# GpSimd's program for the first stage of an adaLN + mixture-of-experts kernel: written out step by step, one copy dropped, the scatters last in each step

## The chip, the cores and the metric

One core of one Trainium2 chip. The metric is the device time of one execution in microseconds (us). Engines go by the profile's names: PE (matmul; PEld its weight loads), DVE (VectorE), ACT (ScalarE), POOL (GpSimd), SP (SyncE, which only issues DMAs here).

## The reference, cut to what matters

```python
x = x + ffn(cond(x, ids...))        # x: (2, 1024, 256), fp32

def cond(x, ...):
    h = ln(x, pw_g[pathway_ids], pw_b[pathway_ids])      # one row of a 250-row table per token
    h = ln(h, cp_g[comp], cp_b[comp]); t = ln(x, tm_g[time], tm_b[time]); s = ln(x, ms_g[scale], ms_b[scale])
    m, n, r = x + mlp_ln(state_1), x + mlp_ln(state_2), x + mlp_ln(state_3)
    w = softmax(aw)
    cat = concatenate([w[0]*h, w[1]*t, w[2]*m, w[3]*n, w[4]*r, w[5]*s])
    return mlp_ln(cat, int_W1, ..., int_g, int_be)       # 1536 -> 256 -> 256, layer norm

def ffn(x):                          # 8 experts, the best 2 for each token
    probs = softmax(x @ w_gate.T); topw, topi = top_k(probs, 2); topw /= sum(topw)
    comb = sum(one_hot(topi) * topw)
    return sum over experts e: comb[:, e] * ((silu(x @ w1[e].T) * (x @ w3[e].T)) @ w2[e].T)
```

## The kernel before, in words

The 2048 tokens are 16 tiles of 128. The kernel has two stages. The first stage computes `cond` and the routing for one tile after the other and scatters every normalized row, once for each of its two experts, with its weight and number, into regions of a buffer in HBM (`routed`). The second stage loads tiles of 128 routed rows, runs each through its expert's three products on PE, and adds the weighted result to the output with an indirect DMA (L538). It starts once all rows are scattered and the regions' ends are padded. The change touches only the first stage.

Each engine has its own program and meets the others at semaphores. In the first stage each engine runs 20 steps, n = 0 to 19, as a software pipeline: in step n it works on several tiles, each a fixed number of tiles ahead of n or behind it. `pipeline` (L82) writes steps 0 to 5 and 14 to 19 out (`HEAD`, `TAIL` = 6) and runs steps 6 to 13 as a hardware loop of 4 rounds of two steps. The work around the change, by engine and in program order:

- **POOL** (`step`, L525): `gather_pw(n+2)` (L469) copies the tile's column of `pw_ids` into the fixed tile `pw_idx` (L473), waits for that copy, and issues the indirect DMA that fetches each token's 2 KB table row into `pw` (L476). `root_a(n+1)` (L498) is a power (L481) for the layer norm of `h`. `scatter(n-4)` (L510) waits for the tile's slots, rows and numbers and issues two indirect DMAs (L517), one for each expert. `root_y(n-2)` is the power for the last layer norm, `exp_gap(n-3)` the power that gives the routing weight (`q_`).
- **DVE** (`step`, L981): `affine_a(n+1)` beside `slots(n-4)`; `gain(n)`; `bias_a(n+1)`, which waits for `root_a(n+1)`; `number_rows(n-3)` (L912), which writes into `y_rows`; then `stats_y(n-2)` beside `route(n-3)`, which waits for PE's logits; `bias_y(n-2)` (L910), which waits for `root_y(n-2)`; and in many steps the rest of a weight unit (L978).
- **ACT** (L656): `copy_gates(n)`, `copy_s1(n-2)`, `affine_y(n-3)`, `norm_x(n+2)`, the rounding of a weight unit (L653), `norm_a(n+1)`, `copy_rows(n-3)` (L623), which also writes into `y_rows`, `silu_1(n-1)`, `norm_y(n-2)` (L621).
- **PE** (L1241): `flip(n)` (L1168), `rank(n-4)`, `flip_s(n-2)`, `flip_y(n-3)` (L1212), which waits for `norm_y`, and between them the parts of `integrate(n-1)`, `project(n-2)` and `logits(n-3)`.
- **SP** (`load_tile`, L413): when PE has finished `integrate` of tile t-2, it loads tile t of the transposed x (L419) and a 1 MB piece of the expert weights (L423). After the last piece it copies x into the output in HBM, 2 MB (L429), and writes two pads (L431, L433).

`y_rows` has two buffers, by the parity of the tile. So `number_rows(i)` and `copy_rows(i)` wait until both scatters of tile i-2 have landed:

```python
def number_rows(i):                                  # DVE, L912
    if not i.is_first(2):
        dve.wait_ge(s_scat[i.parity], i.pair * (16 * K))
def load_tile(t):                                    # SP, L413
    if not t.is_first(2):
        sp.wait_ge(in_done, t.at(1, -1))
```

The functions that the diff touches:

Of the kernel before, what the change touches and what calls it, by code (L numbers as in the profile page):

```python
# [13 lines left out]
I32 = mybir.dt.int32  # L14
U32 = mybir.dt.uint32

P = 128
B, S, D = 2, 1024, 256
T = B * S
NTOK = T // P  # L20
# [61 lines left out]
def pipeline(engine, body, first, last, head, tail):  # L82


    lo, hi = first + head, last - tail
    for n in range(first, lo):
        body(Tile(n // 2, n % 2))
    with engine.Fori(lo // 2, lo // 2 + (hi - lo) // 2) as pair:
        body(Tile(pair, 0).plus(lo % 2))
        body(Tile(pair, 0).plus(lo % 2 + 1))  # L90
    for n in range(hi, last):
        body(Tile(n // 2, n % 2))


def tiles_needed(engine, n, body, last=NT):

    for t in range(LEAST, last):
        with engine.If(n > t):
            body(Tile(t // 2, t % 2))
# [15 lines left out]
def adaln_moe(nc, a, out, routed):  # L115
    with ExitStack() as ctx:
        def sb(name, shape, dt=F32):
            return ctx.enter_context(nc.sbuf_tensor(name, shape, dt))

        def sem(name):  # L120
            return ctx.enter_context(nc.semaphore(name))
# [13 lines left out]
        ln_gb = sb("ln_gb", [P, 2, DC])  # L135
        wgate = sb("wgate", [P, DC, E])
        pw_ids = sb("pw_ids", [P, NTOK], I32)
        pw_idx = [sb(f"pw_idx{p}", [P, 1], I32) for p in range(2)]
        minus_half = sb("minus_half", [P, NTOK])
        gates = sb("gates", [KR, 4 * D], BF16)  # L140
        shifts = sb("shifts", [KR, D], BF16)
# [141 lines left out]
        s_pw = [sem(f"s_pw{p}") for p in range(2)]  # L283
# [48 lines left out]
        meta_step = sem("meta_step")  # L332
        yo_done = sem("yo_done")
        s_add = sem("s_add")
        idx_done = sem("idx_done")
        s_pwid = sem("s_pwid")

        relay_s, relay_p, relay_v = sem("relay_s"), sem("relay_p"), sem("relay_v")
# [15 lines left out]
        def units_beside(t):  # L354


            if not t.is_first(BESIDE):
                return []
            first, last = (SPLIT_B + -(-(E * UNITS - SPLIT_B) * n // BESIDE) for n in (t.at(), t.at() + 1))

            assert last >= min(E, t.at() + 2) * UNITS
            return [Unit(u) for u in range(first, last)]

        def of_pool(u):

            return u.known and u.at() >= SPLIT_B and u.at() % 3 == 2
# [21 lines left out]
        def tile_count(engine):  # L388
            return engine.value_load(n_tiles[0:1, 0:1], min_val=LEAST, max_val=NT)
# [73 lines left out]
        @block.gpsimd  # L463
        def _(pool):
            nc.gpsimd.memset(minus_half[:], -0.5).then_inc(pro_p, 1)
            nc.gpsimd.memset(euler[:], float(np.e)).then_inc(pro_p, 1)
            pool.dma_start(pw_ids[:], a["pw_ids"]).then_inc(s_pwid, 16)

            def gather_pw(t):  # L469
                if not t.is_first(2):  # L470
                    pool.wait_ge(a_step, t.at(AN_, -AN_))
                    pool.sem_inc(relay_p, 1)
                nc.gpsimd.tensor_copy(pw_idx[t.parity][:], pw_ids[:, bass.ds(t.at(), 1)]).then_inc(idx_done, 1)  # L473
                pool.wait_ge(idx_done, t.at(1, 1))
                pool.sem_inc(relay_p, 1)
                nc.gpsimd.indirect_dma_start(  # L476
                    pw[:, t.parity, :], None, a["pw_tab"],
                    bass.IndirectOffsetOnAxis(ap=pw_idx[t.parity][:, 0:1], axis=0)).then_inc(s_pw[t.parity], 16)

            def power(o, base, exponent, s):  # L480
                nc.gpsimd.tensor_tensor(o, base, exponent, ALU.pow).then_inc(s, 1)  # L481

            pool.wait_ge(s_pwid, 16)
            gather_pw(Tile(0, 0))
            gather_pw(Tile(0, 1))
            pool.wait_ge(pro_p, 2)

            pool.wait_ge(pro_v, VARX)
            power(rstd_x[:, 0:FIRST], var_x[:, 0:FIRST], minus_half[:, 0:FIRST], pro_p)
            pool.wait_ge(pro_v, CVE)  # L490
            power(c_ve[:, 3:6], c_ve[:, 0:3], minus_half[0:B, 0:3], pro_p)

            pool.wait_ge(pro_a, 8)
            nc.gpsimd.tensor_tensor(w_x, w_in[:, 4:6, :], w_in[:, 6:8, :], ALU.add).then_inc(pro_p, 1)
            pool.wait_ge(pro_p, 5)
            nc.gpsimd.tensor_tensor(w_x, w_x, w_in[:, 8:10, :], ALU.add).then_inc(pro_p, 1)

            def root_a(i):  # L498
                pool.wait_ge(a_step, i.at(AN_, AN_))
                power(r_a[:], st_a[:, 8:9], minus_half[:, 0:1], ra_done)  # L500

            def root_y(i):
                pool.wait_ge(ly_step, i.at(LYN, LYN))
                power(r_y[:], st_y[:, 8:9], minus_half[:, 0:1], ry_done)

            def exp_gap(i):
                pool.wait_ge(top_step, i.at(TOPN, TOPN))
                power(q_[:], euler[:], gap[:], q_done)

            def scatter(i):  # L510

                pool.wait_ge(slot_step, i.at(SLOTN, SLOTN))
                pool.wait_ge(row_step, i.at(1, 1))
                pool.wait_ge(id_step, i.at(1, 1))
                pool.sem_inc(relay_p, 1)
                for k in range(K):
                    nc.gpsimd.indirect_dma_start(  # L517
                        routed, bass.IndirectOffsetOnAxis(ap=slot[i.parity][:, k:k + 1], axis=0),
                        y_rows[:, i.parity, k, :], None).then_inc(s_scat[i.parity], 16)

            root_a(Tile(0, 0))
            pool.wait_ge(pro_v, VARX2)
            power(rstd_x[:, FIRST:], var_x[:, FIRST:], minus_half[:, FIRST:], pro_p)

            def step(n):  # L525
                for lag, work in ((2, gather_pw), (1, root_a), (-4, scatter), (-2, root_y), (-3, exp_gap)):
                    if n.plus(lag).inside(NTOK):
                        work(n.plus(lag))

            pipeline(pool, step, 0, NTOK + 4, HEAD, TAIL)  # L530

            def add_tile(t):

                if not t.is_first(1):
                    pool.wait_ge(s_add, t.at(16))
                pool.wait_ge(yo_done, t.at(1, 1))
                pool.sem_inc(relay_p, 1)
                nc.gpsimd.indirect_dma_start(  # L538
                    out, bass.IndirectOffsetOnAxis(ap=tok[t.parity][:, 0:1], axis=0),
                    yo[:, t.parity, :], None, compute_op=ALU.add).then_inc(s_add, 16)  # L540

            def rest_of_units(units):
                for u in units:
                    if of_pool(u):
                        pool.wait_ge(split_hi, u.at(1, 1))
                        nc.gpsimd.tensor_tensor(w_lo[:, bass.ds(u.at(2 * I, I), I)], w_all[:, bass.ds(u.at(I, SHIFT * I), I)],  # L546
                                                w_hi[:, bass.ds(u.at(2 * I), I)], ALU.subtract).then_inc(split_lo_p, 1)

            def expert_step(t):
                rest_of_units(units_beside(t.plus(1)))  # L550
                add_tile(t)

            pool.wait_ge(s_out0, 32)
            rest_of_units(units_beside(Tile(0, 0)))
            pipeline(pool, expert_step, 0, LEAST, BESIDE + 1, 0)
            pool.wait_ge(plan_step, PLAN)
            tiles_needed(pool, tile_count(pool), add_tile)
# [815 lines left out]
HEAD, TAIL = 6, 6  # L1373
# [88 lines left out]
```

## Time and profile before

| | us |
|---|---|
| runs shown | 502.21, 503.89, 504.13 |
| median | 503.89 |
| span of the profiled execution | 502.6 |
| PE busy in the span | 417.5 |
| POOL busy in the span | 167.9 |

The profile is of one execution; its span runs from the first to the last instruction. No time of its own is given for it beside the span, which lies 1.3 us under the median of the runs. The first stage takes the span up to about 187 us, the second the rest.

How to read the views: in a timeline row stand the start (us), the duration (us), the engine, the line, the operation, the tiles written and read, and in brackets how long the engine was idle before it and what ended that. For an indirect DMA on POOL the duration is POOL's own work for it; "time to landing" counts from the start of the issue until its semaphore has all its counts. In a table by stretches, each engine's busy time is followed by the number of its instructions; PEclk is the granted clock of PE, 1.00 for 2.4 GHz and 0.50 for 1.2 GHz. Queue q0 carries the DMAs that POOL issues, q1 those of SP.

### The profile page before, as it was taken

The page shows a single profiled execution, that of the slowest core. Times are in us where ns is not written, and L with a number is a line of the kernel's source. Part 1 is how long each engine was busy: PE and PEld are TensorE (multiplying, and loading weights), DVE is VectorE, ACT ScalarE, POOL GpSimd, SP SyncE. Part 2 cuts the span into 40 slices and gives each one's busy share as a digit, 9 for nine tenths or more (in the row PEclk, how much of TensorE's full clock was granted, in tenths as well). Part 3 has the DMA queues.
Part 4 walks back from the last instruction along what each step waited for, and adds up shares of the span by engine and source line. Part 5 has one row for each costly group of instructions (what it writes and reads, how often), then busy time and mean ns, then how long its engine had stood idle before and what let it go on. Part 6 is the DMA issues. An engine that isn't in the chain of part 4 may idle for free.

```text
span 502.6 us, 11618 instructions
## 1 busy us (share of the span) xinstructions
PE 417.5 (83%) x3000; PEld 301.7 (60%) x3036; DVE 317.8 (63%) x971; ACT 239.3 (48%) x490; POOL 167.9 (33%) x170
## 2 busy tenths in 40 slices
PE   5162899999997406899999999999999999999942
PEld 2031687877786303566666676676766767666631
DVE  1377578888873686999975556555565555655530
ACT  2121476677664427787754343443434434344320
POOL 2032348777753521354531212112121121211211
PEclk9766699999999557999999999999999999999986
DMA  8815367677667146621212122121221212212111
GB/s 236 260 65 209 84 218 258 252 258 251 228 224 284 40 116 232 241 33 31 31 32 31 33 35 38 31 31 32 36 36 31 31 32 36 36 31 34 33 25 14
DMA packets 24174, 52.72 MB, mean 105 GB/s; under 512 B 3851, under 2 KB 18972, under 8 KB 23656
## 3 DMA queue, kind: packets, MB, share of 16 engines
q1 hardware_dynamic: 15538, 38.70, 23.2%
q0 software_dynamic: 8032, 13.15, 13.0%
q10 hardware_dynamic: 576, 0.53, 0.3%
q8 instruction: 14, 0.23, 0.2%
q14 instruction: 14, 0.11, 0.1%
HBM read 42.10 MB, written 12.36 MB: 108 GB/s over the span
## 4 chain that ended last, share of the span: by engine, by line
PE 53%; issue 12%; POOL 10%; DVE 9%; DMA 8%; SPq 3%; ACT 2%; POOLq 0%; DVEq 0%; ACTq 0%
PE bank L1272 15%; PE bank L1270 14%; PE bank L1271 13%; DMA w_all<-in_x 5%; PE bank L1307 5%; POOL routed_rows L517 4%; DMA routed_rows<-both,slot 2%; POOL both L476 2%; DVE both L1051 2%; PE bank L1279 2%; PE bank L1194 1%; DVE w_all L978 1%; POOL q_ L481 1%; POOL r_y L481 1%; POOL pw_idx L473 1%
## 5 line engine op out<-in xcount | busy, mean ns | idle before, releaser
L1270 PE MATMUL bank<-w_all,both 128*128 x576 | 176.0, 309 | 4.2 <-DVE both L1038 2.8
L1272 PE MATMUL bank<-w_all,both 128*128 x576 | 174.0, 308 | 2.0 <-issue 0.2
L1271 PE MATMUL bank<-w_all,both 128*128 x541 | 162.5, 304 | 0.0
L538 POOL DMA_INDIRECT out_rows<-both,tok x36 | 55.9, 1553 | 205.0 <-DVE both L1074 195.8
L680 ACT CAST both<-both 128x512 f16<-128x512 f32 x72 | 40.7, 565 | 78.3 <-DVE both L1046 78.3
L1270 PEld LDWEIGHTS bank<-w_all,both 128*128 128x128 f16 x576 | 56.8, 99 | 31.2 <-issue 7.1
L1272 PEld LDWEIGHTS bank<-w_all,both 128*128 128x128 bf16 x576 | 56.8, 99 | 27.5 <-issue 0.7
L1271 PEld LDWEIGHTS bank<-w_all,both 128*128 128x128 f16 x576 | 56.7, 98 | 26.0 <-issue 0.8
L1046 DVE TENSOR_TENSOR both<-both,bank 128x512 f32<-128x512 f32 x72 | 44.6, 619 | 43.5 <-PE bank L1272 40.0
L673 ACT ACTIVATE both<-bank 128x512 f32<-128x512 f32 x72 | 38.9, 540 | 47.9 <-PE bank L1272 47.9
L1051 DVE TENSOR_TENSOR both<-both 128x512 bf16<-128x512 f32 x72 | 50.3, 699 | 8.3 <-ACT both L680 8.3
L653 ACT CAST w_all<-w_all 128x896 f16<-128x896 f32 (+1 forms) x48 | 44.9, 938 | 9.9 <-DVE w_all L978 9.7
L1194 PE MATMUL bank<-w_all,both 128*128 128x256 f32 x192 | 49.0, 394 | 0.0
L1059 DVE COPY both<-bank 128x512 int32<-128x512 int32 x72 | 44.4, 617 | 6.0 <-PE bank L1307 6.0
L978 DVE TENSOR_TENSOR w_all<-w_all 128x896 bf16<-128x896 f32 (+1 forms) x38 | 42.0, 1115 | 1.9 <-ACT w_all L653 1.1
L1038 DVE TENSOR_TENSOR both<-both 128x256 bf16<-128x256 f32 x37 | 17.6, 477 | 37.5 <-ACT both L696 37.5
L1194 PEld LDWEIGHTS bank<-w_all,both 128*128 128x128 f32 x192 | 36.6, 196 | 4.8
L689 ACT ACTIVATE both<-bank,ln_gb 128x128 f32<-128x128 f32 x74 | 29.9, 453 | 19.2 <-PE bank L1279 19.2
L517 POOL DMA_INDIRECT routed_rows<-both,slot x32 | 32.1, 1003 | 17.8 <-DVE slot L971 9.8
L1307 PE MATMUL bank<-ident_h,both 128*128 128x128 f16 x252 | 25.9, 220 | 9.1 <-issue 7.3
L546 POOL TENSOR_TENSOR w_all<-w_all 128x896 bf16<-128x896 f32 x10 | 20.8, 2082 | 35.0 <-ACT w_all L653 35.0
L1307 PEld LDWEIGHTS bank<-ident_h,both 128*128 128x128 f16 x252 | 19.6, 98 | 20.2 <-issue 12.8
(155 smaller groups left out, 572.2 us busy)
## 6 DMA issues: line engine op xcount, KB each, us to landing
w_all<-in_w_exp SPq DMA_DIRECT2D x16, 1008.0 KB, 5.1
w_all<-in_w_exp SPq DMA_DIRECT2D x2, 2688.0 KB, 9.5
both<-routed_rows SPq DMA_DIRECT2D x37, 129.0 KB, 2.0
both<-in_x_t SPq DMA_DIRECT2D x16, 128.0 KB, 2.1
w_all<-in_w_in SPq DMA_DIRECT2D x1, 1536.0 KB, 17.9
w_all<-in_x SPq DMA_DIRECT2D x1, 1536.0 KB, 26.8
w_all<-in_c_w SPq DMA_DIRECT2D x1, 768.0 KB
routed_rows<-pad_rows SPq DMA_DIRECT2D x5, 129.0 KB, 3.6
```

The lines of the kernel that those rows point to most:

```text
L517: nc.gpsimd.indirect_dma_start(routed, bass.IndirectOffsetOnAxis(ap=slot[i.parity][:, k:k + 1], axis=0), y_rows[:, i.parity, k, :], None). ...
L538: nc.gpsimd.indirect_dma_start(out, bass.IndirectOffsetOnAxis(ap=tok[t.parity][:, 0:1], axis=0), yo[:, t.parity, :], None, compute_op=ALU. ...
L653: nc.scalar.copy(w_hi[:, bass.ds(u.at(2 * I), I)], w_all[:, bass.ds(u.at(I, SHIFT * I), I)]).then_inc(split_hi, 1)
L978: nc.vector.tensor_tensor(w_lo[:, bass.ds(u.at(2 * I, I), I)], w_all[:, bass.ds(u.at(I, SHIFT * I), I)], w_hi[:, bass.ds(u.at(2 * I), I)], ...
L1046: nc.vector.tensor_tensor(hh[h], sg[h], bank[2 * h + 1][:, 0:width[h]], ALU.mult).then_inc(h_done[h], 1)
L1051: nc.vector.tensor_tensor(hsp[h].bitcast(BF16)[:, n:2 * n], hh[h], hsp[h].bitcast(F16)[:, 0:n], ALU.subtract).then_inc(lo_done[h], 1)
L1059: nc.vector.tensor_copy(ht[h].bitcast(I32), bank[4 + h][:, 0:width[h]].bitcast(I32)).then_inc(ht_done[h], 1)
L1194: last = mm(o, cat[:, p, n, :], w_in[:, c, :], start=False, stop=(n == 5))
L1270: mm(o, x_hi, w(w_hi, 0), start=first, stop=False)
L1271: mm(o, x_hi, w(w_lo, 1), start=False, stop=False)
L1272: return mm(o, x_lo, w(w_hi, 0), start=False, stop=last)
L1307: last = nc.tensor.transpose(bank[4 + h][:, 0:width[h]].bitcast(dt)[:, cols], hsp[h].bitcast(dt)[:, cols], unit[:])
```

## The change

POOL's 20 steps of the first stage are all written out, with constants in place of loop registers. The index copy, its wait and the semaphore `idx_done` are gone, and the gather reads its column of `pw_ids` directly. In each step the order becomes `root_a(n+1)`, `gather_pw(n+2)`, `root_y(n-2)`, `exp_gap(n-3)`, `scatter(n-4)`.

```diff
--- before.py
+++ after.py
@@ -135,7 +135,6 @@
         ln_gb = sb("ln_gb", [P, 2, DC])
         wgate = sb("wgate", [P, DC, E])
         pw_ids = sb("pw_ids", [P, NTOK], I32)
-        pw_idx = [sb(f"pw_idx{p}", [P, 1], I32) for p in range(2)]
         minus_half = sb("minus_half", [P, NTOK])
         gates = sb("gates", [KR, 4 * D], BF16)
         shifts = sb("shifts", [KR, D], BF16)
@@ -332,7 +331,6 @@
         meta_step = sem("meta_step")
         yo_done = sem("yo_done")
         s_add = sem("s_add")
-        idx_done = sem("idx_done")
         s_pwid = sem("s_pwid")
 
         relay_s, relay_p, relay_v = sem("relay_s"), sem("relay_p"), sem("relay_v")
@@ -470,12 +468,9 @@
                 if not t.is_first(2):
                     pool.wait_ge(a_step, t.at(AN_, -AN_))
                     pool.sem_inc(relay_p, 1)
-                nc.gpsimd.tensor_copy(pw_idx[t.parity][:], pw_ids[:, bass.ds(t.at(), 1)]).then_inc(idx_done, 1)
-                pool.wait_ge(idx_done, t.at(1, 1))
-                pool.sem_inc(relay_p, 1)
                 nc.gpsimd.indirect_dma_start(
                     pw[:, t.parity, :], None, a["pw_tab"],
-                    bass.IndirectOffsetOnAxis(ap=pw_idx[t.parity][:, 0:1], axis=0)).then_inc(s_pw[t.parity], 16)
+                    bass.IndirectOffsetOnAxis(ap=pw_ids[:, t.at():t.at() + 1], axis=0)).then_inc(s_pw[t.parity], 16)
 
             def power(o, base, exponent, s):
                 nc.gpsimd.tensor_tensor(o, base, exponent, ALU.pow).then_inc(s, 1)
@@ -523,11 +518,12 @@
             power(rstd_x[:, FIRST:], var_x[:, FIRST:], minus_half[:, FIRST:], pro_p)
 
             def step(n):
-                for lag, work in ((2, gather_pw), (1, root_a), (-4, scatter), (-2, root_y), (-3, exp_gap)):
+                for lag, work in ((1, root_a), (2, gather_pw), (-2, root_y), (-3, exp_gap), (-4, scatter)):
                     if n.plus(lag).inside(NTOK):
                         work(n.plus(lag))
 
-            pipeline(pool, step, 0, NTOK + 4, HEAD, TAIL)
+            for n in range(NTOK + 4):
+                step(Tile(n // 2, n % 2))
 
             def add_tile(t):
```

## Rows read from the trace of the kernel before

**Rows 1.** Busy time by stretch: steady loop, then the stage's end
```profile
core 0: us, PE busy (x) PEld busy (x) DVE busy (x) ACT busy (x) POOL busy (x), PEclk, DMA share, GB/s
120.00:134.00 14.00, 13.39 (x87) 11.27 (x86) 11.63 (x63) 9.57 (x23) 10.91 (x15) 1.00 0.69 243
163.00:176.00 13.00, 5.92 (x25) 4.51 (x25) 8.77 (x54) 6.30 (x15) 7.18 (x9) 0.57 0.11 41
```

**Rows 2.** Timeline of POOL, two steps of the loop (start us, us, engine, line)
```profile
120.48 0.58 POOL L481 TENSOR_TENSOR r_y<-st_y,minus_half 128x1 f32<-128x1 f32 x1
...
127.99 0.96 POOL L473 COPY pw_idx<-pw_ids 128x1 int32 x1
...
129.82 1.05 POOL L476 DMA_INDIRECT both<-in_pw_tab,pw_idx  x1 [0.87 <-POOL pw_idx L473]
...
131.91 1.02 POOL L517 DMA_INDIRECT routed_rows<-both,slot  x1 [0.39 <-issue]
...
133.23 0.98 POOL L517 DMA_INDIRECT routed_rows<-both,slot  x1 [0.30 <-issue]
...
134.23 0.58 POOL L481 TENSOR_TENSOR r_y<-st_y,minus_half 128x1 f32<-128x1 f32 x1
```

**Rows 3.** Timeline of DVE beside them: the rest of a weight unit
```profile
127.81 1.09 DVE L978 TENSOR_TENSOR w_all<-w_all  x1
```

**Rows 4.** Timeline of PE in the same two steps
```profile
122.04 0.44 PE L1212 MATMUL bank<-ident,both 128*128 128x128 f32 x2 [0.61 <-ACT both L621]
...
127.32 0.60 PE L1168 MATMUL bank<-ident,both 128*128 128x128 f32 x4
...
133.93 0.60 PE L1168 MATMUL bank<-ident,both 128*128 128x128 f32 x4
```

**Rows 5.** Timeline of POOL, an unrolled step near the stage's end
```profile
144.63 0.55 POOL L481 TENSOR_TENSOR r_a<-st_a,minus_half 128x1 f32<-128x1 f32 x1 [2.86 <-DVE st_a L867]
...
145.48 1.03 POOL L517 DMA_INDIRECT routed_rows<-both,slot  x1 [0.30 <-issue]
```

**Rows 6.** One line's instructions, L517, 80 to 148 us: time to landing
```profile
DMA to landing us min/median/max: 2.5/2.6/3.6
```

**Rows 7.** Timeline of all engines, 162 to 176 us: wait's end, and last tile
```profile
162.38 0.17 DVE L915 COPY both<-small 128x2 f32<-128x2 f32 x1 [6.08 <-DMA routed_rows<-both,slot]
...
163.69 0.62 POOL L481 TENSOR_TENSOR r_y<-st_y,minus_half 128x1 f32<-128x1 f32 x1 [4.24 <-DVE st_y L904]
...
164.36 0.55 POOL L481 TENSOR_TENSOR q_<-euler,gap 128x1 f32<-128x1 f32 x1
...
171.82 0.16 DVE L915 COPY both<-small 128x2 f32<-128x2 f32 x1
...
175.15 1.35 POOL L481 TENSOR_TENSOR q_<-euler,gap 128x1 f32<-128x1 f32 x1
```

**Rows 8.** Timeline of SP: expert weight pieces, and the copy into the output
```profile
128.42 0.35 SPq L423 DMA_DIRECT2D w_all<-in_w_exp  x1
...
148.45 0.35 SPq L423 DMA_DIRECT2D w_all<-in_w_exp  x1
...
149.01 0.66 SPq L429 DMA_DIRECT2D out_rows<-in_x  x1
```

**Rows 9.** DMA queues, 129.6 to 132.0 us (queue 0 has no row)
```profile
q1 hardware_dynamic: 99, 0.80, 93.3%
```

**Rows 10.** The gather issued at 129.82: time to landing
```profile
DMA to landing us min/median/max: 4.1/4.1/4.1
```

**Rows 11.** Chain that ended last, the longest piece of the stage's end
```profile
151.92 10.44 DMA routed_rows<-both,slot
```

**Rows 12.** DMA queues, 152.3 to 158.3 us
```profile
q1 hardware_dynamic: 49, 2.06, 99.2%
q0 software_dynamic: 5, 0.02, 0.8%
```

**Rows 13.** The copy into the output (L429): time to landing
```profile
DMA to landing us min/median/max: 11.4/11.4/11.4
```

## The prediction

> **What bounds the kernel now.** The table by stretches comes first: in the steady loop PE is busy 13.39 of 14.00 us at its upper clock level, POOL 10.91, and at the end of the first stage PE only 5.92 of 13.00, at a granted clock of 0.57 [rows 1]. Busy time doesn't decide between PE and POOL, so POOL's timeline is next. Two steps take 134.23 - 120.48 = 13.75 us, 6.87 a step, and POOL goes from one instruction to the next nearly without waiting for another engine; its gaps are those ahead of its own indirect DMAs (0.87, 0.39 and 0.30 us) [rows 2]. PE, in the same time, waits 0.61 us for the normalized y of one step and nearly nothing in the other, which takes 133.93 - 127.32 = 6.61 us [rows 4]. So POOL sets the pace, and PE could go at no less than about 6.4 us a step (13.75 - 0.61, halved, and a few tenths of smaller gaps off). The most that a free POOL can give in steady state is some 0.45 us a step.
>
> Below, r(k) is the start of the power `root_y` of tile k, which POOL runs in step k+2.
>
> **The copy dropped.** In one step of the two the copy takes 0.96 us, and its wait adds 0.87: 1.83 us from 127.99 to the gather at 129.82 [rows 2]. It ends at 128.95, just behind the DVE instruction of L978, which ends at 128.90 [rows 3]: it was held for as long as that ran. POOL's own work in a step falls to power 0.85 to the DMA behind it [rows 5], gather 1.05, power 0.6, power 0.85, scatter 1.32 to the second and 0.98 for it [rows 2]: 5.65 us. POOL then has over a microsecond of slack, and the copy is worth all that the next bound leaves. What is late next?
>
> **Unrolling.** Gaps ahead of DMAs are alike in unrolled steps (power at 144.63, scatter at 145.48) [rows 5] and in the loop, so I give it 0, with 0.1 us a step either way.
>
> **The scatters moved behind both powers.** Each step's two DMAs, formerly ahead of `root_y(n-2)`, now follow `exp_gap(n-3)`. That closes a ring of waits: `number_rows(n-3)` on DVE can't write before scatter(n-5) of the step before has landed; `stats_y(n-2)` and `route(n-3)` are queued behind it; `root_y` and `exp_gap` need these; and scatter(n-4) is behind `exp_gap`. ACT's `copy_rows` waits with it, with `silu_1` and `norm_y` behind, but its 0.7 us end before the power does. Sum of the ring, if nothing holds the scatter's data:
> - landing to r: 163.69 - 162.36 = 1.33 [rows 7, 11]
> - r to `exp_gap`: 164.36 - 163.69 = 0.67 [rows 7]
> - to the first scatter 0.85 [rows 5], to the second 1.32 [rows 2], to its landing 2.6 (median) [rows 6].
>
> That is 6.77 us a step, 0.1 less than now: with this order alone the copy's gain is nearly used up.
>
> But the data will be held. SP asks for a weight piece at r(k) + 7.94 (120.48 to 128.42) [rows 2, 8], because `flip_y` of PE waits on r and the piece on PE's end of the step. In the trace, from 129.6 to 132.0 only queue 1 moves data, at 93% of the engines' time [rows 9], though the gather was issued at 129.82; that one lands after 4.1 us, at 133.92, 5.5 us after the piece was asked for [rows 10, 8]. Before the change the scatters come when the piece is nearly through (131.91 and 133.23). After it, the scatters go out 1.5 and 2.8 us after r, the piece some 0.5 us after r: both fall into its transfer. Both scatters together have about the gather's bytes, so I take 5.6 us from asking to landing. Then r(k+2) = r(k) + 7.94 + 5.6 + 1.33 = r(k) + 14.9 for two steps, against 13.75: a loss of 0.6 us a step. Ends: 13.5 (not held) and 15.8 (gather and scatters queued together, 0.9 more, the long end of [rows 6] against its median). I take 14.9, since the gather of [rows 10] is the nearest row. From r(3) to r(12) that makes four pairs and one step of 6.8, 66.4, against 9 x 6.87 = 61.9: +4.5; with the first such wait, about +0.7, r(12) is 5 us late, and so is the last piece's request (148.45 + 5.5 = 154).
>
> The gather, now behind `root_a`, goes out later in its step, but still about 3 us before `affine_a` wants it; its cover is that slack, and without it each step would lose up to 1 us.
>
> **The end of the stage.** SP issues the copy into the output 0.56 us behind the last piece [rows 8]; it lands after 11.4 us [rows 13], 12.0 after the piece's request. From 152.3 to 158.3 queue 1 has 99% and queue 0 five packets [rows 12], and scatter(11), issued at 151.92, needs 10.44 us [rows 11]: DVE stands for 6.08 us until 162.38 [rows 7]. Now scatter(10) was ahead of this traffic; after the change it goes out 1.5 and 2.8 us after r(12), which is behind the copy's issue. So the wait comes one tile earlier, and more of the ring is left behind it: landing 12.4 us after the request (between 12.0 and 162.36 - 148.45 = 13.9), 166.5; r(13) 167.8; r(14) 174.6 against 163.69; r(15) 181.4; scatter(13) lands and `number_rows(15)` runs 5.4 us later, 186.8 against 171.82; the last `exp_gap` 1.5 us on, 188.3 against 175.15 [rows 7]. That is +13.2. Two additions: PE stands still from about 160 to 168 in this case, and the stop at this place now is followed by a granted clock of 0.57 [rows 1], mostly the lower level of 1.2 GHz, at which the PE work between r(13) and r(15) takes longer than the ring (0 to 2.3 us); and a scatter whose issue falls on an L978 may be held until it ends, as the copy was [rows 2, 3] (0 to 0.6 each, three times). I add 0.8. The Trainium skill (SBUF — State Buffer, Who interferes with whom) says that a DVE instruction with two SBUF inputs, as this one, and a GpSimd instruction that reads SBUF exclude each other; if the scatter's issue counts as such, the second addition is at its upper end and the sum is near 519. The plan, the pads and the second stage follow the last tile as before, later by 14.
>
> **Sum.** 502.6 + 14.0 = 516.6 for the profiled execution; it lies 1.3 under the median of 503.89, so 517.9, rounded 518.0.
>
> **Rivals.**
> - *Held by the pieces, but not by the copy (20%).* The steady loss stays, 5 us. Scatter(10) slips in between the piece and the copy: it lands 5.6 after 154, r(13) 161; scatter(11) waits for the end of the copy, r(14) 168.3, r(15) 175.1, the last `exp_gap` 182: +7, 511. For: the scatter is ready before the piece ends. Against: of scatter(11) only five packets moved while the copy ran [rows 12].
> - *Not held at all (20%).* Rows 9 might show a late start of the gather only. Then the ring is 6.77: -2 us by r(12), the wait at the end is over when the copy into the output is, 1 to 2 us earlier than now, and then two ring steps, 13.5 us, stand where `number_rows` went from 162.38 to 171.82 in 9.4 [rows 7]; of these +4.1 the last `exp_gap`, 1.5 behind it and not 3.3, gives 1.8 back. Together about 0: 504. The trace speaks against it, since queue 1 alone fills [rows 9]. By the Trainium skill (DMA: Bandwidth & Descriptors, Queues, rings and completion order) a DMA engine goes round its queues by packets, so a scatter would not wait for a whole piece; by that rule this is the case and the time stays where it was.
> - *POOL's relief wins, on the other side (10%).* If POOL's own 6.87 us is all that holds the step and the landings stay at the short end of 2.5 [rows 6], the ring is 6.65 and PE's floor 6.4 close below: -0.3 to -0.45 a step over ten steps, the end as in the case before: 500. It decides from a landing under 2.7 us beside the weight piece.
> - *Half held (8%).* Pairs of 14.2 us: +2 and a wait at the end as in one of the first two cases: 507.
>
> **How the numbers follow.** The forecast has 42%. Slower by over 0.5% (2.5 us, about what a measurement of this kernel can tell from no change) are the forecast, the first and the last rival and a small part of the second: 0.74. Within 0.5%: most of the second, 0.13. Faster: the third and a rest, 0.13. The range begins at 502.5, which takes in the second rival, and ends at 521, the forecast with both additions at their upper ends; about 2 in 10 are outside.
>
> **What would show it.** In the changed profile: DVE's `number_rows` (L915 now) waits for the scatter's DMA in nearly every step, not once; the median landing of the scatters rises from 2.6 to over 3.5; two steps take 14.9 us; POOL waits for DVE ahead of `root_y`; PE's wait ahead of L1212 grows over 1 us; the long wait at the end is that of scatter(10), and the second stage is unchanged in length. A pair under 13.7 us, or landings of 2.6, would prove the hold wrong; a long wait at scatter(11) would make the first rival right.

## The result

The changed kernel takes 535.43 us (median of 4 runs, 535.01 to 535.75), the kernel before 503.61 on the same chip (502.21 to 504.13): 1.0623 times as long, with an interval of 1.0595 to 1.0652. That is 31.8 us slower, where +14 was forecast. The profiled execution has a span of 533.9 us against 502.6. The second stage keeps its length: from the last `exp_gap` to the end it is 533.9 - 205.68 = 328.2 us, and was 502.6 - 175.15 = 327.4. So all but 1 us was lost in the first stage.

**The profile after.** Line numbers are a few lower than before: L911 is `number_rows` (L915 before), L900 the end of `stats_y` (L904), L512 the scatter (L517), L471 the gather (L476), L476 the powers (L481), L421 the weight piece (L423), L974 the rest of a weight unit on DVE (L978).

The table of waits from 75 to 170 us comes first (engine, tile and line, releaser: us in total, times, longest). Before, the largest wait of this stretch was ACT's for PE, 15.3 us in all, and the only one for a scatter's landing on DVE was 6.1 us, once.

```profile
POOL r_y L476 <- DVE st_y L900: 32.4, 11, 5.1
DVE both L911 <- DMA routed_rows<-both,slot: 22.8, 10, 4.5
ACT both L624 <- DMA routed_rows<-both,slot: 15.4, 6, 3.8
...
PE bank L1234 <- DVE seen L942: 14.2, 5, 3.5
```

This is the ring of the forecast: DVE stands for the scatters of the tile before, POOL stands for DVE ahead of `root_y`, and the next scatters are behind that. PE stands as well, but at the rank (L1234) and not at `flip_y` (L1208, L1212 before), where one wait of 0.3 us is left.

POOL's timeline for two steps, the part that answers to [rows 2]:

```profile
126.55 0.55 POOL L476 TENSOR_TENSOR r_y<-st_y,minus_half 128x1 f32<-128x1 f32 x1 [5.09 <-DVE st_y L900]
127.32 0.55 POOL L476 TENSOR_TENSOR q_<-euler,gap 128x1 f32<-128x1 f32 x1 [0.21 <-DVE seen L942]
128.18 1.29 POOL L512 DMA_INDIRECT routed_rows<-both,slot  x1 [0.32 <-issue]
129.78 0.96 POOL L512 DMA_INDIRECT routed_rows<-both,slot  x1 [0.30 <-issue]
...
134.22 0.56 POOL L476 TENSOR_TENSOR r_y<-st_y,minus_half 128x1 f32<-128x1 f32 x1 [1.68 <-DVE st_y L900]
134.90 0.55 POOL L476 TENSOR_TENSOR q_<-euler,gap 128x1 f32<-128x1 f32 x1
135.77 1.02 POOL L512 DMA_INDIRECT routed_rows<-both,slot  x1 [0.32 <-issue]
137.09 0.96 POOL L512 DMA_INDIRECT routed_rows<-both,slot  x1 [0.30 <-issue]
...
143.90 0.56 POOL L476 TENSOR_TENSOR r_y<-st_y,minus_half 128x1 f32<-128x1 f32 x1 [4.04 <-DVE st_y L900]
```

The steps alternate: 7.67 us, in which the scatters land at once, and 9.68 us, in which they are held; 17.35 for this pair against 13.75 before [rows 2]. SP's timeline gives the weight piece of the same pair, and DVE's the two ends of `number_rows`' waits and the L974 beside the first scatter:

```profile
135.85 0.35 SPq L421 DMA_DIRECT2D w_all<-in_w_exp  x1
```

```profile
127.49 1.09 DVE L974 TENSOR_TENSOR w_all<-w_all  x1
...
132.57 0.17 DVE L911 COPY both<-small 128x2 f32 x1 [0.89 <-DMA routed_rows<-both,slot]
...
142.40 0.17 DVE L911 COPY both<-small 128x2 f32 x1 [3.51 <-DMA routed_rows<-both,slot]
```

The piece is asked for 0.08 us behind the start of the first scatter's issue. The DMA queues follow (packets, MB, share of 16 engines), first from 136.6 to 140.2 us, then queue 0 from 140.2 to 142.4; then the scatters' landing from 80 to 170 us:

```profile
q1 hardware_dynamic: 156, 1.01, 92.4%
q0 software_dynamic: 1, 0.00, 0.3%
...
q0 software_dynamic: 175, 0.52, 59.1%
```

```profile
DMA to landing us min/median/max: 2.5/3.8/6.3
```

Queue 1 moves the piece of 1.01 MB, and queue 0 moves one packet in 3.6 us, though both scatters have been issued (135.77 and 137.09); its other 175, with those of the gather issued at 138.83, go in the next 2.2 us. These two scatters land after 5.8 and 5.2 us. The median landing was 2.6 [rows 6].

What PE does in such a pair, first its timeline, then busy time and clock by stretch (columns as in [rows 1]):

```profile
127.30 0.18 PE L1234 MATMUL bank<-oh_sum,before 128*128 128x8 bf16 x1 [3.54 <-DVE seen L942]
...
128.80 1.91 PE L1187 MATMUL bank<-w_all,both 128*128 128x256 f32 x4
```

```profile
97.00:162.00 65.00, 52.91 (x305) 43.66 (x303) 39.49 (x215) 33.83 (x81) 33.58 (x42) 0.89 0.58 189
127.80:131.10 3.30, 3.15 (x11) 2.25 (x10) 3.15 (x16) 3.24 (x8) 2.65 (x4) 0.50 0.18 69
```

PE stands 3.54 us, for the one-hot sums that DVE makes behind its wait, and then runs at a granted clock of 0.50, which is 1.2 GHz: four matmuls of L1187 take 1.91 us here, and 1.03 at 136.33. In the steady loop of before the clock was 1.00 [rows 1].

The end of the stage, from the chain that ended last, and POOL's timeline:

```profile
164.61 2.89 DMA routed_rows<-both,slot
...
171.70 10.53 DMA routed_rows<-both,slot
```

```profile
183.56 0.57 POOL L476 TENSOR_TENSOR r_y<-st_y,minus_half 128x1 f32<-128x1 f32 x1 [10.89 <-DVE st_y L900]
...
205.68 1.34 POOL L476 TENSOR_TENSOR q_<-euler,gap 128x1 f32<-128x1 f32 x1 [3.28 <-DVE seen L942]
```

The 10.53 us are those of the second scatter(10), behind the copy into the output; in [rows 11] it was scatter(11) with 10.44.

### The profile page after: what moved, and what is told of

The parts are those of the page before. It is cut to its first block, busy times and chain, and to the rows that moved or that the text cites. A ratio compares the mean times of both kernels' runs of the same rounds, so it can differ in the third digit from the quotient of the medians.

```text
span 533.9 us, 11529 instructions
## 1 busy us (share of the span) xinstructions
PE 426.6 (80%) x3000; PEld 307.6 (58%) x3036; DVE 318.7 (60%) x971; ACT 240.2 (45%) x490; POOL 162.0 (30%) x154
## 4 chain that ended last, share of the span: by engine, by line
PE 52%; DMA 17%; DVE 11%; issue 9%; POOL 4%; SPq 3%; ACT 2%; DVEq 0%; POOLq 0%; ACTq 0%
PE bank L1268 14%; PE bank L1266 14%; PE bank L1267 12%; DMA routed_rows<-both,slot 8%; DMA w_all<-in_x 5%; PE bank L1303 5%; DMA both<-in_pw_tab,pw_ids 3%; POOL routed_rows L512 2%; PE bank L1187 2%; DVE both L1047 2%; PE bank L1275 1%; PE bank L1219 1%; DVE w_all L974 1%; DVE both L1042 1%; POOL r_y L476 1%
## 5 line engine op out<-in xcount | busy, mean ns | idle before, releaser
L974 DVE TENSOR_TENSOR w_all<-w_all 128x896 bf16<-128x896 f32 (+1 forms) x38 | 42.0, 1114 | 1.8 <-ACT w_all L649 0.8
L512 POOL DMA_INDIRECT routed_rows<-both,slot x32 | 33.4, 1045 | 9.6 <-issue 9.6
L1303 PEld LDWEIGHTS bank<-ident_h,both 128*128 128x128 f16 x252 | 19.6, 98 | 20.9 <-issue 13.5
## 6 DMA issues: line engine op xcount, KB each, us to landing
w_all<-in_w_in SPq DMA_DIRECT2D x1, 1536.0 KB, 18.2
```

What stands on the lines that cost most here:

```text
L512: nc.gpsimd.indirect_dma_start(routed, bass.IndirectOffsetOnAxis(ap=slot[i.parity][:, k:k + 1], axis=0), y_rows[:, i.parity, k, :], None). ...
L974: nc.vector.tensor_tensor(w_lo[:, bass.ds(u.at(2 * I, I), I)], w_all[:, bass.ds(u.at(I, SHIFT * I), I)], w_hi[:, bass.ds(u.at(2 * I), I)], ...
L1303: last = nc.tensor.transpose(bank[4 + h][:, 0:width[h]].bitcast(dt)[:, cols], hsp[h].bitcast(dt)[:, cols], unit[:])
```

## The experiments

All are one edit, or two, on the changed kernel (E2: on the one before). Ratios are to the kernel before on the same chip.

**The order alone, and all but the order (E1, E2).** Which part of the change makes the loss?

```diff
E1 (changed kernel, old order)
-((1, root_a), (2, gather_pw), (-2, root_y), (-3, exp_gap), (-4, scatter))
+((2, gather_pw), (1, root_a), (-4, scatter), (-2, root_y), (-3, exp_gap))
E2 (kernel before, new order; loop and index copy kept): the reverse
```

> The changed kernel with the order of each step put back (gather, root_a, scatter, root_y, exp_gap); written out and without the index copy, as changed. My theory: the new order alone makes the loss, and the copy and the loop's form are worth what a free POOL can give down to PE's floor, 0.3 to 0.45 us a step over some ten steps: 499 to 501 us. Rival: reading the index column directly or the longer program costs something itself: 504 us or more.

> The kernel before with only the order of each step changed; loop and index copy kept. My theory: the same ring of waits, the copy hidden in POOL's slack or at most 1 us a step on the ring: 533 to 545 us. Rival (the missing copy or the written-out program makes the loss): 504 to 510 us.

E1: 502.54 us, 0.9995 (0.9979 to 1.0011), above the 499 to 501 expected and below the rival's 504. E2: 544.19, 1.0823 (1.0795 to 1.0851), within its 533 to 545. The order alone makes the loss, and under it the copy (with the loop) costs 8.8 us, 544.19 - 535.43, where it costs next to nothing under the old one. Of these, 6.7 us are there at r(3) (95.28 against 88.59), in steps that both kernels write out, so the form of the loop is not what costs them. Without the order the copy's gain is small: the pair takes 13.4 us (111.84 to 125.25) against 13.75, and these runs can't tell the whole kernel's time from the one before. POOL, freed, now waits for DVE ahead of `root_a`, 11.7 us in this stretch.

**Which of the two moves (E6, E7).**

```diff
E6 (gather back at the head, scatter last)
+((2, gather_pw), (1, root_a), (-2, root_y), (-3, exp_gap), (-4, scatter))
E7 (gather behind root_a, scatter back ahead of root_y)
+((1, root_a), (2, gather_pw), (-4, scatter), (-2, root_y), (-3, exp_gap))
```

> The changed kernel with the gather back ahead of root_a; the scatter stays last. My theory: nearly all of the loss is the scatter's place; the gather's costs 1 to 4 us by DVE's waits for the table rows in the first steps: 529 to 535 us. Rival (the gather behind root_a is what makes the landings and waits long): under 520 us.

> The changed kernel with the scatter back ahead of both powers; the gather stays behind root_a. My theory: the ring is open, and the gather's slack covers most of it: 503 to 506 us beside 502.5 of the run with the old order. Rival (the gather's place is a large part): above 510 us.

E6: 534.54 us (526.04 to 538.34 over 6 runs), 1.0612 (1.0575 to 1.0649). The scatters' move alone makes the whole loss. Its profile is of the execution of 526.04; the other five took 533.67 to 538.34. In that one PE stands 2.60 us ahead of L1234 at 105.57 and 1.39 at 122.14, and yet the clock stays at 1.00 (columns as in [rows 1]):

```profile
97.00:162.00 65.00, 55.73 (x336) 44.03 (x334) 44.57 (x241) 36.74 (x91) 37.80 (x47) 1.00 0.62 204
```

Its four pairs from 86.82 to 153.18 take 16.6 us each.

E7: 517.76, 1.0270 (1.0225 to 1.0314), against 503 to 506 expected: this one fell. The gather's move isn't free where the scatters stay ahead of `root_y`. The table of waits of E7 on DVE doesn't name the gather at all in 75 to 170 us; its largest there is for POOL:

```profile
DVE nm_y L906 <- POOL r_y L476: 13.9, 10, 2.1
```

So the data come in time, and it is the issue that costs. POOL's timeline, first E7, then E1 at the same place:

```profile
116.38 0.55 POOL L476 TENSOR_TENSOR r_a<-st_a,minus_half 128x1 f32<-128x1 f32 x1 [1.88 <-DVE st_a L863]
117.18 1.03 POOL L471 DMA_INDIRECT both<-in_pw_tab,pw_ids  x1 [0.24 <-issue]
118.51 0.99 POOL L512 DMA_INDIRECT routed_rows<-both,slot  x1 [0.31 <-issue]
119.81 0.97 POOL L512 DMA_INDIRECT routed_rows<-both,slot  x1 [0.30 <-issue]
121.31 0.56 POOL L476 TENSOR_TENSOR r_y<-st_y,minus_half 128x1 f32<-128x1 f32 x1 [0.54 <-DVE st_y L900]
```

```profile
113.40 1.37 POOL L471 DMA_INDIRECT both<-in_pw_tab,pw_ids  x1 [0.24 <-issue]
115.85 0.57 POOL L476 TENSOR_TENSOR r_a<-st_a,minus_half 128x1 f32<-128x1 f32 x1 [1.08 <-DVE st_a L863]
116.71 1.02 POOL L512 DMA_INDIRECT routed_rows<-both,slot  x1 [0.28 <-issue]
118.03 0.97 POOL L512 DMA_INDIRECT routed_rows<-both,slot  x1 [0.30 <-issue]
119.01 0.59 POOL L476 TENSOR_TENSOR r_y<-st_y,minus_half 128x1 f32<-128x1 f32 x1
```

POOL and DVE hand work to each other twice a step: `root_y`, then `nm_y` and `affine_a` on DVE, then `root_a`. In E1 the gather is issued in the stretch from `root_y` to `root_a`, where POOL has to wait for DVE anyway (1.08 us are still left). In E7 it stands between `root_a` and `root_y`, where POOL has next to no time to spare and DVE waits for it: 1.03 + 0.31 = 1.34 us a step. Measured over four pairs: 16.0 each (88.97 to 152.94) against 13.5 in E1 (84.79 to 138.68), 1.3 a step. From r(1) to r(12) it comes to 12.4 of E7's 15 us over E1 (72.30 to 160.11 against 70.50 to 145.87).

**Which of the two waits (E3, E13, E14).** DVE's `number_rows` and ACT's `copy_rows` both wait for the scatters. They are moved behind all other work of their step:

```diff
E3 = both; E13 = DVE's alone; E14 = ACT's alone
-alive((0, gain), (1, bias_a), (-3, number_rows))
+alive((0, gain), (1, bias_a))
...
     rest_of_unit(u)
+alive((-3, number_rows))
-alive((1, norm_a), (-3, copy_rows), (-1, silu_1), (-2, norm_y))
+alive((1, norm_a), (-1, silu_1), (-2, norm_y), (-3, copy_rows))
```

> The changed kernel with number_rows(n-3) moved to the end of DVE's step and copy_rows(n-3) to the end of ACT's, so that nothing stands behind their wait for the scatters. My theory: the ring opens, the step falls to PE's 6.4 to 6.6 us, one wait for the copy into the output stays: about 504, 499 to 510 us. Rival (the loss is from scatters or gathers being late as such, whoever waits): above 525 us.

> The changed kernel with number_rows alone moved to the end of DVE's step; ACT's copy_rows stays ahead of silu_1. Theory (the wait that costs is DVE's, since st_y stands behind it and root_y waits for st_y; ACT's wait only delays silu_1 and norm_y): 511 to 518. Rival (ACT's wait takes its place, as silu_1 feeds PE and norm_y the rest): 522 to 533.

> The changed kernel with ACT's copy_rows alone moved to the end of ACT's step; DVE's number_rows stays ahead of st_y. Theory as for the DVE one: the ring through DVE stays closed, so little is gained: 530 to 536. Rival (ACT's wait is the one that stops PE and brings the half clock): 512 to 525.

E3: 511.38 us, 1.0168 (1.0147 to 1.0189). E13: 518.77, 1.0285 (1.0241 to 1.0329), 0.8 above its theory's upper end. E14: 534.67, 1.0613 (1.0549 to 1.0677), within its theory's 530 to 536. So 24 of the 32 us hang on where the engines stand for a scatter. DVE's place is worth 17 and ACT's alone nothing that can be told, but once DVE's is moved, ACT's is worth another 7 (518.77 - 511.38). E13's table of waits, 75 to 170 us:

```profile
ACT both L624 <- DMA routed_rows<-both,slot: 30.1, 11, 9.1
POOL r_y L476 <- DVE st_y L900: 19.2, 12, 3.4
```

ACT now stands for scatters twice as long as in the changed kernel and the kernel is 17 us faster: `stats_y`, which `root_y` needs, is ahead of DVE's wait. E3 is 7 above the 504 expected and 1.4 past the upper end. Its pairs are back at 13.4 to 14.7 us, and a wait of 5.17 is left in front of L911 at 162.21, for the scatters that meet the copy into the output.

**What holds the scatters (E4, E12).** E4 asks for each weight piece only when the scatters of the tile are through; E12 cuts the copy into the output into 16 pieces of 128 rows, one behind each weight piece.

```diff
E4 (SP's 16 steps written out)
+if not t.is_first(5):
+    i = t.plus(-5)
+    sp.wait_ge(s_scat[i.parity], (i.pair + 1) * (16 * K))
+    sp.sem_inc(relay_s, 1)
 sp.dma_start(w_all[...], a["w_exp"][...])...
E12 (also E8, E9 and E11)
 sp.dma_start(w_all[...], a["w_exp"][...])...
+sp.dma_start(out[bass.ds(t.at(P), P), :], a["x"][bass.ds(t.at(P), P), :]).then_inc(s_out0, 16)
-sp.dma_start(out[0:T, :], a["x"]).then_inc(s_out0, 16)
```

> The changed kernel with each weight piece asked for only after the scatter of the step before has landed (SP's program written out for it). My theory that the piece's transfer holds the scatters: landings fall from 5.2 to 6.3 us back to 2.5 to 3.2 us, two steps take 14 to 15.4 us in place of 17.4 to 19.7, and the copy into the output, now behind scatter(10), no longer holds that one: 508 to 517 us. Rival (landings are long for another reason, the gather behind them for one): landings stay over 5 us and the time over 527 us.

> The changed kernel with the output copy cut into 16 pieces of 128 rows, one behind each weight piece; all else as changed. Theory (the one long step of 14.7 at the end is scatter(10) behind the whole copy, worth about 6 over a usual step): 527 to 531. Rival (the pieces of the copy now lie in front of every scatter of the loop and lengthen the hold of each pair by about what the end gains): 533 to 538.

E4: 521.04 us, 1.0366 (1.0333 to 1.0399); pairs of 14.5 to 15.8 (14.95 from 102.00 to 116.95). From 80 to 160 us the scatters land as before the change:

```profile
DMA to landing us min/median/max: 2.5/2.7/3.6
```

So the weight piece is what held them. Its hold is worth 14 of the 32 us, 13.7 of them by r(12) (155.15 against 168.82), and what it brings on PE is in this sum: in E4 the clock is 1.00 from 80 to 170 us, so it can't be added to what E5b gives below. The forecast of 508 to 517 was too low. The piece now goes out beside the next gather, from 1.0 us ahead of its issue to 1.4 behind, and DVE waits 9.2 us for gathers in 75 to 165, which it does not do at all in the changed kernel. E12: 531.71, 1.0561 (1.0519 to 1.0603), between the two expectations, nearer to the theory. The long step becomes shorter, from 183.56 - 168.82 = 14.74 us to

```profile
169.27 0.55 POOL L476 TENSOR_TENSOR r_y<-st_y,minus_half 128x1 f32<-128x1 f32 x1 [3.94 <-DVE st_y L900]
...
180.05 0.56 POOL L476 TENSOR_TENSOR r_y<-st_y,minus_half 128x1 f32<-128x1 f32 x1 [6.94 <-DVE st_y L900]
```

10.78, and the pairs stay as they were. So the copy in one piece costs 3.7 us here.

**TensorE's half clock in the loop (E5, E5b).** Products that nobody reads are added to PE where it stands, in every second step, so that it does not stop.

```diff
 alive((0, flip))
+if n.parity == 1 and n.plus(-4).inside(NTOK) and n.plus(0).inside(NTOK):
+    for _ in range(12):          # E5b: range(6)
+        mm(bank[4][:, D:2 * D], ident[:], w_in[:, 0, :], start=True, stop=True)
 alive((-4, rank), (-2, flip_s), (-3, flip_y))
```

> The changed kernel with 12 idle products (fp32 128x256, some 2.6 us in all at the upper clock level, into an unread part of a PSUM bank) ahead of rank in every odd step of PE, where it stands still for 3.5 us. The result is the same. My theory: the stop is followed by a granted clock of 0.5, which lengthens the PE work that the next weight piece and flip_y wait for; kept busy, PE keeps 1.0 and two steps get 1 to 1.5 us shorter: 527 to 532 us. Rival (the clock is lost beside the ring, not on it): 534 to 540 us, though the clock stays up.

> The changed kernel with 6 products added in each odd step of PE between the flip and the rank (about 2.6 us by the 5.24 us that 12 of them took), inside the stop of 3.5 us. They compute nothing that is used. Theory: the stop starts a stretch of half clock of 3.4 us, which costs 1 to 1.4 us a pair; filled, the clock stays at 1.0 until the end of the stage and the pairs go from 18.2 to about 17: 529 to 533. Rival (the time at half clock lies beside the scatters' ring and is worth nothing): 534 to 537, with the same pairs.

E5: 540.83 us, 1.0735 (1.0700 to 1.0770), above both expectations. The 12 products took 5.4 us, longer than the stop, and lay on the path themselves: as sized it doesn't price the clock. E5b: 530.78, 1.0537 (1.0493 to 1.0581), within its theory's 529 to 533. Its stretch, same columns as above:

```profile
97.00:162.00 65.00, 63.93 (x388) 54.16 (x388) 45.87 (x252) 38.59 (x92) 37.51 (x47) 1.00 0.62 206
```

The clock is 1.00 all through, with no stop over 0.3 us, and the pairs fall from 18.2 to 16.1, the mean of four (from 97.76 to 162.01). The last `exp_gap` starts at 197.42, 8.3 us earlier; the median is 4.65 us lower. Some 2.7 us of the lead were lost again behind that, and why is open. PE is busy 63.93 of 65 us here, so the added products may themselves hold the step, and the 2.1 us a pair are the least that stop and half clock cost. The execution of E6 above bears this out without added products: clock at 1.00, pairs of 16.6, and 8.5 us below the median of its kernel. No run separates the stop from the half clock behind it in full.

**Is there a second ring through the gather? (E10)** E6 and E3 together: gather at the head of the step, scatter last, both waits last.

> The changed kernel with the gather back at the head of POOL's step and the waits for the scatters moved last on DVE and ACT: both rings open, scatter still behind the power steps, output copy whole. Theory of two rings: it comes down to 500 to 505, with DVE hardly waiting for a gather (under 1 us in the loop). Rival (one ring only, the rest of e3's loss lies elsewhere, in the end of the stage or on PE): as e3_waits_last, 509 to 513.

515.21 us, 1.0232 (1.0195 to 1.0268). Both expectations fell: it is slower than E3 by 4. DVE doesn't wait for the gather any more, but POOL's timeline shows what E7 showed, with the sides exchanged:

```profile
116.31 0.55 POOL L476 TENSOR_TENSOR r_y<-st_y,minus_half 128x1 f32<-128x1 f32 x1 [1.50 <-DVE st_y L900]
...
119.56 0.97 POOL L512 DMA_INDIRECT routed_rows<-both,slot  x1 [0.30 <-DVE both L853]
120.83 0.98 POOL L471 DMA_INDIRECT both<-in_pw_tab,pw_ids  x1 [0.30 <-issue]
121.83 0.58 POOL L476 TENSOR_TENSOR r_a<-st_a,minus_half 128x1 f32<-128x1 f32 x1
123.91 0.55 POOL L476 TENSOR_TENSOR r_y<-st_y,minus_half 128x1 f32<-128x1 f32 x1 [1.50 <-DVE st_y L900]
```

With the scatters last, POOL is full from `root_y` to `root_a` and idle from there to the next `root_y`. In the changed order the gather is issued in that idle stretch, where it costs POOL nothing; at the head of the step it adds 0.98 + 0.30 to the full one, which had 0.3 to 0.7 us to spare in E3, and a step takes 7.4 us (101.44 to 146.01, six steps) where E3's takes 7.1 (99.45 to 141.81). E3's waits of DVE for the gather, 4.6 us in eight waits, are gone, but what they were worth is not shown, as the issue costs more; E9 below leaves 1.1 us over the kernel before for them and all else. The place of the gather is right or wrong by which side of `root_a` has the slack.

**Versions without the loss (E8, E9, E11).** E8 is E1 with the output copy spread as in E12; E9 is E3 with it; E11 is E8 with both waits last.

> The run with the old order, written out and without the copy, with the 2 MB copy of x into the output cut into 16 pieces of 128 rows, one behind each weight piece, in place of one DMA behind the last. My theory: DVE's one wait of 4.9 us for the scatters and with it the stop of PE go, 128 KB more per step are carried by free DMA time: 496 to 499 us. Rival (the wait only moves, or the small copies hold the gathers and scatters in every step): 502 us or more.

> The changed order of POOL with the waits for the scatters last on DVE and ACT (as in e3_waits_last, 511.4) and the output copy cut into 16 pieces of 128 rows, one behind each weight piece. If what was left of the loss in e3 is the single wait of over 5 us of scatter(10) behind the output copy plus the second ring through the gather, spreading the copy takes the first and leaves the second: 505 to 509. If nothing but the place of the waits mattered, it comes to what e8_old_order_spread had, 499 to 501.

> e8_old_order_spread (499.8) with number_rows and copy_rows last in their steps of DVE and ACT. Theory: with the old order on POOL the scatters land in time, so the place of these waits is worth little: 498 to 500.5. Rival: DVE still loses some tenths of a us in each second step to the weight piece, and it gains 2 to 4: 496 to 498.

E8: 499.84 us (499.51 to 499.89), 0.9914 (0.9883 to 0.9944), faster than both kernels and 0.8 above the 496 to 499 expected. E9: 504.27, 1.0021 (0.9998 to 1.0045), 7.1 below E3 and just under the 505 to 509 expected: of E3's rest nearly all is the single wait behind the copy. E11: 503.33, 0.9996 (0.9976 to 1.0015), against 498 to 500.5: with the old order, waits at the end of the step cost 3.5 us, and why is open.

## Why the prediction was wrong

Its direction held, and so did the ring through DVE and POOL and the hold by the weight piece. Its size did not, nor did its account of PE: +31.8 us against +14, and 535.4 lies outside the range of 502.5 to 521. Of 17.3 us that the last `exp_gap` is later than forecast (205.68 against 188.3), 16 are there by r(12): it was to be 5 late and is 168.82 - 147.80 = 21.0 late.

- *POOL's pace and the copy dropped.* Right in substance: without the order the pair falls by 0.35 us (E1). The bound on a free POOL was 0.45 a step; 0.17 came.
- *Unrolling at 0, and the gather's move at 0.* No run takes the loop's form by itself; with the copy it comes to nothing that can be told under the old order (E1). The gather's 0 is right for this kernel: E6 and the changed kernel are 0.9 apart, and E10 is slower than E3. But the reason given, slack of the data of some 3 us, left out the issue. Its 1.34 us a step cost nothing only because the change also moved the scatters out of the stretch from `root_a` to `root_y`; with them in it, E7 pays them in full.
- *The ring.* Right for DVE and POOL: the table of waits shows DVE's for the scatters ten times and POOL's for DVE ahead of `root_y` eleven. E13 against E14 shows that it closes through `number_rows` first; with that moved, `copy_rows` still costs 7 us. Wrong for PE: its wait ahead of L1212, which was to grow over 1 us and to which the request of the piece was tied, is one of 0.3 us, and PE stands 14.2 us ahead of L1234 for DVE's one-hot sums.
- *Held by the weight piece.* Right: one packet of queue 0 beside 156 of queue 1, and E4. The Trainium skill (DMA: Bandwidth & Descriptors, Queues, rings and completion order) says that a DMA engine goes round its queues by packets, and that it drains a whole packet, typically 9 to 17 descriptors, before it switches. The prediction read this as if a scatter need not wait for a piece, and that did not come. Whether the rule itself fails is not shown: 156 of the profile's packets on 16 engines are about ten for each, and if these are what the page calls descriptors, one packet of the page can be an engine's whole share.
- *The length of a pair*, "r(k+2) = r(k) + 7.94 + 5.6 + 1.33 = r(k) + 14.9": this is the step that failed. Four pairs from r(3) at 88.59 to r(11) at 161.38 take 18.2 each. With the piece asked for at 98.07, 117.46, 135.85 and 153.06, and L911 running at 105.37, 125.05, 142.40 and 159.87, the three terms measure 9.64, 7.06 and 1.50. Forecast were 7.94, 5.6 and 1.33. Four times 3.3 is 13.3 of the 16; the first held step, 2.8 late at r(3) and not 0.7, is most of the rest.
- *What was left out of it.* PE's stop was priced at the end of the stage only. In the loop DVE's wait keeps back the one-hot sums, PE stands 3.5 us at the rank and then runs at half clock, and so the piece is asked for later and the next work comes later to DVE. With PE filled (E5b: pieces asked at 105.68, 121.82, 137.87 and 153.91) the three terms are 8.20, 6.42 and 1.44: stop and half clock are at least 2.1 of the 3.3 us. The other 1.2 at most are mis-sized terms: two scatters behind a piece land 0.8 later than the one gather from which 5.6 was taken, and 7.94 rested on a step of 6.41 in the trace of before (r at 120.48 and 126.89), where the ring's own sum is 6.77 and the measured unheld step 7.13.
- *The end of the stage.* Right: the long wait is that of scatter(10), 10.53 us, and r(12) to r(13) takes 14.74 against 15.0 forecast. What follows to the last `exp_gap` takes 22.1 against 20.5 + 0.8. E12 prices the copy's part at 3.7 us.
- *A scatter's issue on an L978 (L974 now).* Right: it is held. The L974 from 127.49 ends at 128.58; the issue that starts at 128.18 overlaps it by 0.40 us and is 0.27 longer than the 1.02 of an issue without one. At 90.13 the overlap is 0.27 and the addition 0.14:

```profile
89.31 1.09 DVE L974 TENSOR_TENSOR w_all<-w_all 128x896 bf16<-128x896 f32 x1
...
90.13 1.16 POOL L512 DMA_INDIRECT routed_rows<-both,slot  x1 [0.31 <-issue]
```

  E1's gather at 113.40 overlaps the L974 from 112.78 by 0.47 and is 0.35 longer. In all three the issue ends 0.89 or 0.90 us behind the DVE instruction, so all but about its first 0.12 us waits for that instruction's end. The upper end of 0.6 did not come, as the overlap was 0.41 at most from 80 to 170 us. The Trainium skill's sentence on two-input DVE instructions and GpSimd excluding each other (SBUF — State Buffer, Who interferes with whom) agrees with these rows.
- *The rivals.* None came. "Held by the pieces, but not by the copy" fell with scatter(10)'s 10.53 us, the others with the landings of 5.2 to 6.3 us beside a piece and the pairs of 18.2.

## What to carry to other kernels

A DMA that an in-order engine waits for ahead of its critical work closes a ring as soon as the DMA's issuer waits for that engine: price the ring, and look whether the wait can stand last in its step (here 24 of 32 us) before the issue is moved. Price every engine that stands still in the ring by its clock afterwards too, in each turn of it and not only at the end. Where two engines hand work back and forth, an issue costs nothing on the side of the hand-over that has slack and its full duration, start gap included, on the other (here 1.3 us a step); moving a neighbour can exchange the sides.

## What the hardware showed that I had not expected

- In 3.6 us beside a transfer of 1.01 MB by SP, queue 0 moved one packet (0.3% of the engines' time against 92.4%), though two scatters had been issued, and 175, the gather's with them, in the 2.2 us behind that. From 90 to 165 us the scatters of held steps landed after 5.2 to 6.3 us, the others after 2.5 to 3.2.
- An indirect DMA's issue on POOL that starts while an L974 runs on DVE ends 0.89 or 0.90 us behind that instruction's end (129.47 against 128.58, 91.29 against 90.40, and E1's gather at 114.77 against 113.87); without one beside it a scatter's first issue takes 1.02.
- A stop of PE of 3.54 us in the loop was followed by a stretch at a granted clock of 0.50; with up to 2.8 us of products in such stops the clock stayed at 1.00 from 97 to 162 us. In the profiled execution of E6 it stayed at 1.00 over the same stretch with a stop of 2.60 us in it.
